# Two of the loads of a graph-network kernel are issued by ScalarE's queue instead of SyncE's

### Which function is being tuned?

```python
def gcn(x, adj, W, b):                      # x 128x256 per graph, adj 128x128
    return jnp.einsum('bnm,bmh->bnh', adj, jnp.einsum('bnf,fh->bnh', x, W)) + b

h = jnp.maximum(_layernorm(x), 0.0)
y = relu(gcn(h, adj, W1, b1)); y = relu(gcn(y, adj, W2, b2)); x = x + gcn(y, adj, W3, b3)
h = jnp.maximum(_layernorm(x), 0.0)
q, k = jnp.split(h @ Wqk, 2, axis=-1)
w = mask / 16 * jnp.einsum('bid,bid->bi', q, jnp.einsum('bij,bjd->bid', adj, k * mask[:, :, None]))
out = x + softmax(w, axis=1)[:, :, None] * (h @ Wv)
```

### What does the change do?

`first` and `w1` are issued by ScalarE's queue, ahead of all else that ScalarE does. SyncE's queue issues the other loads in the order that they had. The loading functions get the queue as an argument and move out of SyncE's block.

```diff
 SP_ORDER = """
-x:0 x:1 first:0 adj:1 weight:w1 weight:w2 x:2 adj:2 weight:w3 x:3 adj:3 qk:0 qk:1 b3:0 weight:wv
+x:0 x:1 adj:1 weight:w2 x:2 adj:2 weight:w3 x:3 adj:3 qk:0 qk:1 b3:0 weight:wv
+"""
+ACT_LOADS = """
+first:0 weight:w1
 """
...
+        def load_x(queue, p):
+            queue.dma_start(x_pair[p][:], x[p]).then_inc(x_loaded[p], 16)
+
+        def load_first(queue, _):
+            queue.dma_start(first[:], first_in).then_inc(adj_loaded[0], 16)
...
+        def load_weight(queue, name):
+            queue.dma_start(raw[name][:], weights[name]).then_inc(weight_loaded[name], 16)
...
         @block.sync
         def _(sp):
...
             for what, at in steps_of(SP_ORDER):
-                load[what](at)
+                load[what](sp, at)
...
         @block.scalar
         def _(act):
+            for what, at in steps_of(ACT_LOADS):
+                load[what](act, at)
+
```

More of the change, by code:

```diff
@@ L224, in gnn_kernel, with load_adj, load_qk, load_b3 @@
         out_stored = sem("out_stored")
+        def load_x(queue, p):
+            queue.dma_start(x_pair[p][:], x[p]).then_inc(x_loaded[p], 16)
+        def load_first(queue, _):
+            queue.dma_start(first[:], first_in).then_inc(adj_loaded[0], 16)
+        def load_adj(queue, p):
+            queue.dma_start(aT[p][:], adjT[p - 1]).then_inc(adj_loaded[p], 16)
+        def load_qk(queue, d):
+            queue.dma_start(qk[:, d], qkT[d]).then_inc(qk_loaded[d], 16)
+        def load_weight(queue, name):
+            queue.dma_start(raw[name][:], weights[name]).then_inc(weight_loaded[name], 16)
+        def load_b3(queue, _):
+            queue.dma_start(b3_all[:], b3.partition_broadcast(P)).then_inc(b3_loaded, 16)
+        load = {"x": load_x, "first": load_first, "adj": load_adj, "qk": load_qk, "weight": load_weight, "b3": load_b3}
         block = ctx.enter_context(nc.Block())
```

### What does the profiler show before the change?

One profiled execution on the slowest core, in us unless ns is written; L12 is line 12 of the kernel. 1 busy time (PEld: TensorE's weight loads), 2 busy tenths in 40 slices (PEclk: granted clock), 3 DMA queues, 4 the chain that ended last, 5 costly groups with the idle time before them and its releaser, 6 DMA issues.

```text
span 57.2 us, 1146 instructions; the slowest of 8 cores (56.1 to 57.2 us)
## 1 busy us (share of the span) xinstructions
PE 51.6 (90%) x395; PEld 47.4 (83%) x395; DVE 42.9 (75%) x132; ACT 32.6 (57%) x67; POOL 29.8 (52%) x34
## 2 busy tenths in 40 slices
PE   1999693999899999999999999999999999999900
PEld 0343583899899999999999999999999999989800
DVE  2048916999782859998785999999979999538630
ACT  4405143055467993964957997979978781036000
POOL 4004500270699969988999787699840000002600
PEclk9999999999999999999999999999999999999997
DMA  0694899996300000000000000000000000000694
GB/s 0 155 297 138 216 258 302 331 287 188 126 0 0 11 6 0 0 0 0 0 0 0 0 0 17 0 0 0 0 0 0 0 0 0 0 11 0 232 359 143
DMA packets 3029, 4.40 MB, mean 77 GB/s; under 512 B 336, under 2 KB 1488, under 8 KB 3024
## 3 DMA queue, kind: packets, MB, share of 16 engines
q1 hardware_dynamic: 3024, 4.33, 25.2%
HBM read 3.28 MB, written 1.05 MB: 76 GB/s over the span
## 4 chain that ended last, share of the span: by engine, by line
PE 70%; DMA 11%; DVE 10%; SPq 3%; issue 1%; DVEq 0%
PE psum L599 57%; DMA w_raw<-in_w 11%; PE psum L688 6%; PE psum L639 3%; PE psum L722 3%; DVE feat_lo L486 2%; DVE stats L443 2%; SPq L231 1%; DVE w_hi L427 1%; DVE feat_lo L499 1%; DVE w_lo L431 1%; DVE x_pair L562 1%; DVE feat_hi L492 1%; SPq L237 1%; SPq L234 1%
## 5 line engine op out<-in xcount | busy, mean ns | idle before, releaser
L298 POOL TENSOR_TENSOR rstd<-mv,minus_half 128x2 f32<-128x2 f32 x8 | 7.1, 894 | 7.9 <-DVE mv L452 7.9
L443 DVE BATCH_NORM_STATS2 stats<-x_pair 128x6 f32<-128x256 f32 x16 | 6.0, 417 | 2.5 <-DMA x_pair<-in_x 2.4
L335 ACT ACTIVATE h<-x_pair,shift,rstd 128x256 f32<-128x256 f32 x12 | 6.6, 596 | 1.9 <-DVE shift L459 1.9
L322 POOL TENSOR_TENSOR x_pair<-x_pair,agg 128x512 f32<-128x512 f32 x1 | 1.3, 1293 | 9.8 <-ACT agg L407 9.8
L317 POOL TENSOR_TENSOR feat_lo<-feat,feat_hi 128x512 fp32r<-128x512 f32 x4 | 5.4, 1355 | 1.0 <-DVE feat_hi L508 0.9
L361 ACT ACTIVATE feat<-psum,first 128x256 f32<-128x256 f32 x8 | 3.4, 470 | 4.4 <-PE psum L599 4.3
L611 PE MATMUL psum<-zeros 128*128 128x512 bf16 x12 | 4.7, 577 | 1.2 <-DVE zeros L419 1.2
L308 POOL TENSOR_TENSOR x_pair<-x_pair,b_all 128x512 f32<-128x512 f32 x4 | 5.6, 1411 | 0.0
L599 PE MATMUL psum<-w_hi,feat_hi 128*128 128x256 f32 x32 | 5.4, 291 | 0.2 <-DVE feat_hi L495 0.2
L599 PE MATMUL psum<-w_hi,feat_lo 128*128 128x256 f32 x32 | 5.3, 289 | 0.0
L599 PE MATMUL psum<-w_lo,feat_hi 128*128 128x256 f32 x32 | 5.1, 282 | 0.0
(11 more groups left out here) (97 smaller groups left out, 149.9 us busy)
## 6 DMA issues: line engine op xcount, KB each, us to landing
x_pair<-in_x SPq DMA_DIRECT2D x4, 256.0 KB, 5.1
w_raw<-in_w SPq DMA_DIRECT2D x3, 256.0 KB, 6.6
qk<-in_qkT SPq DMA_DIRECT2D x2, 256.0 KB, 7.5
out<-x_pair SPq DMA_DIRECT2D x4, 128.0 KB, 1.9
out<-x_pair SPq DMA_DIRECT2D x2, 256.0 KB, 2.2
aT<-in_adjT SPq DMA_DIRECT2D x3, 128.0 KB, 6.6
wv_raw<-in_wv SPq DMA_DIRECT2D x1, 256.0 KB, 7.4
first<-in_first SPq DMA_DIRECT2D x1, 134.0 KB, 4.3
```

The lines of the kernel that those rows point to most:

```text
L298: pool.tensor_tensor(rstd[p][:], mv[p][:, :, 1], minus_half[:], ALU.pow).then_inc(rstd_made[layer], 1)
L335: nc.scalar.activation(dst[p][:, g], x_pair[p][:, g], ACT.Relu, bias=shift[p][:, g:g + 1], scale=rstd[p][:, g:g + 1]).then_inc(made, 1)
L443: last = nc.vector.bn_stats(stats[p][:, g, 0:6], x_pair[p][:, g, :])
```

### How fast was the old version?

| | before |
|---|---|
| time, median of 3 | 58.92 us (58.39 to 58.97) |
| profiled execution, its own time | 59.04 us |
| its span on the slowest core (core 5) | 57.2 us |
| spans of the 8 cores | 56.2, 56.1, 56.5, 56.3, 56.2, 57.2, 56.5, 56.4 us |
| mean granted clock of the cores | 0.993 to 1.000 |
| busy: TensorE, VectorE, ScalarE, GpSimd | 90%, 75%, 57%, 52% |
| read from HBM by a core | 3.28 MB |

### Faster or slower?

Change in run time: +4.5%.

The kernel became slower: 61.64 us as the median of 4 runs (61.32 to 62.47) against 58.91 us before. The ratio is 1.045 with a 95% interval of 1.034 to 1.056.

The account below looks back on a forecast made before the run. TensorE is nearly always busy from about 14.6 us, so only the earlier wait for first operands could shrink. The slowest span was to go from 57.2 to about 56.7 us: 58.92 - 0.45, about 58.5 us, range 57.7 to 59.4.

Parts of the forecast that it names:

- The waits for `first` and w1 go on every core: Before the first products: the wait for w1 goes, up to 1.4 us on core 5, 0.2 to 0.4 us on the others.
- The delay of the chain from x0 to the first product is 0.3 us: `first` beside x0 holds x0 back up to 0.45 us, w1 as much to x1; 0.3 us taken for the chain.
- The DMA engines are shared with x0: From 2.9 to 4.3 us the DMA engines are nine tenths busy at 297 GB/s; `first` (134 KB) now moves beside x0.
- The other side, x1 a microsecond late and 59.5 us: Rival, 0.22 for slower: w1 and `first` take half the DMA engines from x0, x1; every core loses about 0.8 us.
- SyncE's remaining loads are issued up to 0.9 us earlier: On SyncE's queue, everything behind `first` and w1 is issued up to 0.9 us earlier.

### Why was the prediction wrong?

The main cause of the slowdown is that the first two x pairs (x0 and x1) arrive late. The block with the first adjacency (`first`) and w1, 390 KB, are issued at 0.72 and 1.16 us, the one with x0 and the other with x1. VectorE, which needs both pairs before the first product can start, begins x0 at 4.53 us in place of 3.56 us and x1 at 6.81 us in place of 4.80 us (medians of the 8 cores). The first product starts at 8.18 us in place of 6.44 us, and on five of eight cores TensorE's clock falls to half behind the longer pause, which costs about 1.5 of the 2.6 us.

- **The waits for `first` and w1 go on every core.** Right: both are gone from the profile, the 1.55 us on the slowest core too. Their worth, forecast as up to 1.4 us on that core and 0.2 to 0.4 us on the others, was about right as well: from first product to end that core had taken 57.2 - 6.45 = 50.75 us and the others about 49.7 us, and the three cores that kept their clock after the change took 49.4 to 49.5 us. But it could only be collected by a chain that did not start later.
- **The delay of the chain from x0 to the first product is 0.3 us.** This is the step that failed. I took the size of the competing load over the peak rate, 134 KB at 297 GB/s, at most 0.45 us, and w1 "as much to x1". Even at that rate the 256 KB of w1 are 0.86 us, and both loads together 1.3 us, so 0.3 us for the chain had no working behind it. Measured are 0.97 us for x0, 2.0 us for x1 and 1.74 us for the first product. The row of rates that I used held a warning: the slice behind the one at 297 GB/s has 138 GB/s. Before the change a core moved 798 to 888 KB from 2 to 6 us, and x0 and x1 (512 KB) were the first of them. With `first` and w1 among them x1 is one of four transfers of 902 KB together, which as an estimate are through at about 6 us; the last part of x1 landed at 6.45 to 7.64 us. With the same loads in one queue, `first` ahead of x1 and w1 behind, x0 was back at 3.69 us but x1 still at 6.56 us and the time 61.55 us; with both queues and ScalarE's two issues 0.8 us later, behind x1's, x1 was begun at 5.06 us and the time fell to 59.97 us. Both say that most of the cost is that other loads are issued ahead of x1 or with it, not that there are two queues. Nor are the bytes the whole story: with one queue core 1 had moved the 646 KB of x0, `first` and x1 by about 5.2 us, but eight of the 16 parts of x1 landed only at 6.46 to 6.78 us; eight packets of 2 KB that began about 3.6 us had taken 2.0 to 2.2 us each, where the median one takes 0.08 us. Before the change x1 was complete by 4.64 us on every core, ahead of this dip. The prediction never asked how much x1 had to spare: 0.2 to 0.7 us.
- **The DMA engines are shared with x0.** True in direction, when both queues start together: x0 was begun at 3.69 us with that order in one queue, at 4.53 us with two, and at 3.67 us with two where ScalarE's loads were issued 0.8 us later. The Trainium skill says, in "DMA: Bandwidth & Descriptors", section "Queues, rings and completion order", that each DMA engine takes turns between the queues that have work, a packet at a time; the trace agrees, with x0 0.84 us later though it is still the first issue of its queue. The same page's section "Issuing engines are not separate DMA queues" says that issuing from several engines saves only the issuing time; here too the issue of `first` and w1 came 0.90 and 1.40 us earlier, and the first product came later.
- **The other side, x1 a microsecond late and 59.5 us.** That case, with a chance of 0.22 for slower, had the right mechanism at half its size (x1 was 2.0 us late), and it stopped at the late data. TensorE's clock was missing from both sums altogether. With 17 warm-up products in place of 12, and the same loads, the clock stayed at 0.992 or more on every core and the time was 59.93 us, 2.0% above the kernel before in place of 4.5%: about 1.5 of the 2.6 us went with the clock. In the changed kernel the granted clock of core 1 was 0.54 of full speed from 9.0 to 12.6 us, after 2.67 us without a product. "TensorE: Matmul & The Clock Gate" of the Trainium skill, Part 1, has two levels, 1.2 GHz for an idle array and 2.4 GHz for a busy one, and the trace agrees: 0.50 to 0.52 from 10 to 12 us on the cores that fell, 1.0 on the others.
- **SyncE's remaining loads are issued up to 0.9 us earlier.** True, and I counted it for nothing. With w2 and all behind it held back until x1 was there, x1 was still begun at 6.51 us in the median in place of 6.81 us, so they make up little of its lateness. With ScalarE's two issues moved behind x1, w1 was waited for 0.8 to 1.4 us on six cores, where it had been up to 0.45 us on all but one before the change. That SyncE's loads, which now share the engines with w1, are the reason was not tested.

What stays open: why the flow of the DMA engines drops between 4 and 6 us, so that some parts of a load come up to 2 us behind the others, and why the delay of x0 doesn't follow the size of what moves beside it. Nor was it tried to keep two queues with x1 at the head of the second one.

### What carries over to other kernels?

In this kernel the order in which the first loads were issued acted as a priority list over both queues together. The second queue had `first` and w1 issued 0.90 and 1.40 us earlier, and what it paid for that was x0 and x1. So before a load is moved to the head of a second queue, look in the trace for what is needed next and was not waited for: x1 had only 0.2 to 0.7 us of slack. Size the delay by all the bytes that now share the engines with the load, at the rate of the stretch in which it lands and not at the peak (about 6 us for x1 here, where my peak rate gave half a microsecond of delay). Here even that came out too early, as a load is there only when its last part is. Add the cost of the lower clock when a pause of TensorE grows.

### What did the runs show of the hardware?

- The dip. On core 1 the engines moved 309 KB in the microsecond from 3 us, then 158 and 99 KB, then 306 KB, before the change; with `first` second in one queue, 233, 139, 93 and 235 KB. Before the change seven loads of 1.5 MB in all had been issued by 4 us, so nothing was lacking in the queue. Part of the dip are slow packets: of those that began from 3.3 to 5.5 us, 3 to 13 on each core took over 1 us before the change, and up to 14 with `first` second in one queue, where the median packet of 2 KB takes 0.08 us; none that began earlier did. What holds them up the traces don't show. In the latter kernel the 16 parts of x1 fell in two groups on seven of eight cores, 8 to 15 of them landed by 5.03 us and the rest at 5.17 to 7.10 us.
- A load of 134 KB on a second queue, issued together with x0, delayed x0 by 1.35 us in the median; 256 KB delayed it by 1.66 us, both together by 0.97 us, and 16 KB still by 0.4 us. The delay is no simple function of the bytes.
- The length of a pause does not alone decide on the clock. In the change, pauses of 1.31, 1.33 and 1.61 us kept it and pauses of 1.83 to 2.67 us lost it; but with `first` alone on the second queue a core lost it after 1.74 us (mean clock 0.971), and with all loads in one queue another kept it through 3.07 us (mean clock 1.0).
